# Rebuilding the prologue of a four-layer expert kernel: loads in pieces, first-sample masks, warming matmuls

### What is the reference?

```python
def _L0(x, y, weight, mask, bias):          # first linear: weights mixed per sample, G = 8, O = T = 256
    masked_w = weight * mask[None, :, :]
    w_bot = jnp.einsum('bg,got->bot', y, masked_w)
    return jnp.einsum('bnt,bot->bno', x, w_bot) + bias
def _L1(x, ...):                            # SwiGLU, one expert per sample, hidden 512
    expert = jnp.argmax(opcode_onehot, axis=-1)
    ...
    hidden = jax.nn.silu(up) * gate
    out = jnp.einsum('bsh,bdh->bsd', hidden, wd) + bd[:, None, :]
    return out
x = x + _L0(x, cond_8, ...)
x = x + _L1(x, cond_8, ...)
x = x + _L2(x, cond_8, ...)                 # GeGLU, top 2 of 8 experts and a shared one, hidden 1024
x = x + _L3(x, cond_8, ...)                 # linear with low-rank parts mixed per sample
```

### What does the change do?

The mixing weights come in six pieces in place of four, with the mask in two halves and an identity tile between them; x of sample 0 comes in two halves and the first expert chunk in two tiles. The small operands come in one transfer. VectorE masks only the first sample's weights in the prologue, adds the identity to them (so that the linear layer's product holds the residual, and x isn't added), and the seven other samples' raw mixtures are copied out of PSUM by VectorE and ScalarE, to be masked one sample at a time in the walk. Without a residual to add, `xs_hi` and `xs_lo` of sample 0 are made straight from PSUM with the bias, and x is written later (`keep_first_input`). The products of the first tile have an order of their own, with finer waits. Six matmuls on a zeroed tile stand ahead of TensorE's work. The normalising of the routing weights moves from the end of the prologue to the last SwiGLU sample.

```diff
+OWN_GROUPS = CT * 4
+QUARTER = DIM // GROUP // 4
+MIX_PIECES = ((0, 2), (2, 4), (4, 8), (8, 12), (12, 14), (14, 16))
+WARMING = 6
...
+        own_banks = (ps_first, ps_second, ps_first, ps_out)
+        def own_bank(g):
+            return own_banks[g // CT][:, g % CT, :]
+        def own_rows(g):
+            q = g // CT
+            return slice(q * QUARTER * GROUP, (q + 1) * QUARTER * GROUP)
+        def own_copy_places(g):
+            return (own_w[:, g % CT, 1:, own_rows(g)].rearrange("p b (r s) -> p r b s", s=GROUP),
+                    own_bank(g).rearrange("p (r b s) -> p r b s", r=QUARTER, b=BATCH)[:, :, 1:, :])
...
-            sp.dma_start(cond[:, :, :], cond_in).then_inc(cond_landed, 16)
-            quarter = DIM // GROUP // 4
-            for i in range(4):
-                sp.dma_start(mix_w[:, quarter * i:quarter * (i + 1), :],
-                             mix_w_in[:, quarter * i:quarter * (i + 1), :]).then_inc(mix_w_landed[i], 16)
-                if i == 0:
-                    sp.dma_start(mask[:, :, :], mask_in).then_inc(mask_landed, 16)
-            sp.dma_start(x[:, 0], x_in[0]).then_inc(x_landed[0], 16)
+            def load_mix_w(i):
+                rows = slice(*MIX_PIECES[i])
+                sp.dma_start(mix_w[:, rows, :], mix_w_in[:, rows, :]).then_inc(mix_w_landed[i], 16)
+            def load_mask(m):
+                columns = slice(m * P, (m + 1) * P)
+                sp.dma_start(mask[:, :, columns], mask_in[:, :, columns]).then_inc(mask_landed[m], 16)
+            for i in range(3):
+                load_mix_w(i)
+            sp.dma_start(eye[:, :], eye_in).then_inc(eye_landed, 16)
+            load_mask(0)
+            load_mix_w(3)
+            for c in range(CT):
+                sp.dma_start(x[:, 0, c, :], x_in[0, :, c, :]).then_inc(x0_landed[c], 16)
+            load_mask(1)
+            load_mix_w(4)
+            load_mix_w(5)
...
-            load_swiglu(0, 0)
+            e = expert(0, 0)
+            for n in range(CHUNK):
+                tile = slice(n * TILE_W, (n + 1) * TILE_W)
+                sp.dma_start(raw_chunk[:, 0, tile], swiglu_w_in[e, 0][:, tile])\
+                  .then_inc((first_tile_landed, raw_landed[0])[n], 16)
+            sp.dma_start(swiglu_bias[:, 0, :], swiglu_bias_in[e]).then_inc(bias_landed[0], 16)
+            sp.dma_start(raw_chunk[:, 1, :], swiglu_w_in[e, 1]).then_inc(raw_landed[1], 16)
...
+                    if layer == SWIGLU and is_at(b, 0) and j == 1:
+                        pe.wait_ge(own_copied_act, (4, 2)[n])
...
+            def own_products(g, rows):
+                c = g % CT
+                bank = own_bank(g)
+                for r in rows:
+                    at = r % QUARTER
+                    last = pe.matmul(bank[:, at * P:(at + 1) * P], mix_w[:, r, c * P:(c + 1) * P],
+                                     mixer[:, :, :].rearrange("p b s -> p (b s)"), start=True, stop=True)
+                return last
+            def first_linear():
+                def product(m, c, w, x_part, start=False, stop=False):
+                    return pe.matmul(ps_mix[:, m, :], w[:, c, m * P:(m + 1) * P], x_part[:, c, :],
+                                     start=start, stop=stop)
+                pe.wait_ge(wm_lo_done, 1)
+                for c in range(CT):
+                    pe.wait_ge(xm_hi_done, c + 1)
+                    product(0, c, wm_hi, xm_hi, start=c == 0)
+                    product(0, c, wm_lo, xm_hi)
+                    pe.wait_ge(xm_lo_done, c + 1)
+                    last = product(0, c, wm_hi, xm_lo, stop=c == CT - 1)
+                last.then_inc(mix_done, 1)
+                pe.wait_ge(wm_hi_done, 2)
+                for c in range(CT):
+                    product(1, c, wm_hi, xm_hi, start=c == 0)
+                    product(1, c, wm_hi, xm_lo)
+                pe.wait_ge(wm_lo_done, 2)
+                for c in range(CT):
+                    last = product(1, c, wm_lo, xm_hi, stop=c == CT - 1)
+                last.then_inc(mix_done, 1)
+            def first_products():
+                def product(n, c, w, x_part, start=False, stop=False):
+                    at = (n * CT + c) * P
+                    return pe.matmul((ps_first, ps_second)[n][:, 0, :], w[:, 0, at:at + P], x_part[:, 0, c, :],
+                                     start=start, stop=stop)
+                pe.wait_ge(own_copied_act, 3)
+                pe.wait_ge(ring_hi_done, 1)
+                pe.wait_ge(xs_hi_done, 1)
+                product(0, 0, ring_hi, xs_hi, start=True)
+                product(1, 0, ring_hi, xs_hi, start=True)
+                pe.wait_ge(first_tile_lo, 1)
+                product(0, 0, ring_lo, xs_hi)
+                pe.wait_ge(xs_lo_done, 1)
+                product(0, 0, ring_hi, xs_lo)
+                pe.wait_ge(xs_hi_done, 2)
+                product(0, 1, ring_hi, xs_hi)
+                product(0, 1, ring_lo, xs_hi)
+                pe.wait_ge(first_tile_lo, 2)
+                product(1, 0, ring_lo, xs_hi)
+                pe.wait_ge(xs_lo_done, 2)
+                product(0, 1, ring_hi, xs_lo, stop=True).then_inc(first_done, 1)
+                product(1, 0, ring_hi, xs_lo)
+                product(1, 1, ring_hi, xs_hi)
+                product(1, 1, ring_lo, xs_hi)
+                product(1, 1, ring_hi, xs_lo, stop=True).then_inc(second_done, 1)
+            pe.wait_ge(warm, 1)
+            for _ in range(WARMING):
+                pe.matmul(ps_mix[:, 0, 0:P], hidden[:, 0, 0:P], hidden[:, 0, 0:P], start=True, stop=True)
             pe.wait_ge(mixer_ready, 1)
-            quarter = DIM // GROUP // 4
-            for g in range(OWN_GROUPS):
-                q, c = divmod(g, CT)
-                pe.wait_ge(mix_w_landed[q], 16)
-                wait(pe, own_ready, g - 3)
-                bank = (ps_first, ps_second)[g % 2][:, g // 2 % 2, :]
-                for r in range(quarter):
-                    last = pe.matmul(bank[:, r * P:(r + 1) * P], mix_w[:, q * quarter + r, c * P:(c + 1) * P],
-                                     mixer[:, :, :].rearrange("p b s -> p (b s)"), start=True, stop=True)
-                last.then_inc(own_made, 1)
-            mixed_linear(0, 0)
-            pe.wait_ge(own_ready, OWN_GROUPS)
-            hidden_products(SWIGLU, 0, 0, 0)
+            for i, (start, end) in enumerate(MIX_PIECES):
+                pe.wait_ge(mix_w_landed[i], 16)
+                q = start // QUARTER
+                for c in range(CT):
+                    g = q * CT + c
+                    if q == 2:
+                        pe.wait_ge(own_copied_dve, c + 1)
+                        pe.wait_ge(own_first, 1)
+                    last = own_products(g, range(start, end))
+                    if end % QUARTER == 0:
+                        last.then_inc(own_made, 1)
+            first_linear()
+            first_products()
...
-            act.dma_start(mixer_parts[:, :], mixer_parts_in).then_inc(mixer_parts_landed, 16)
-            act.dma_start(mix_bias[:, :], mix_bias_in).then_inc(linear_bias_landed, 16)
-            act.dma_start(base_bias[:, :], base_bias_in).then_inc(linear_bias_landed, 16)
+            act.dma_start(params[:, :], params_in).then_inc(params_landed, 16)
...
+                if layer == 0:
+                    act.wait_ge(own_masked, b)
...
+                    if layer == SWIGLU and is_at(b, 0) and j == 0:
+                        copy_own(6)
+                        copy_own(7)
...
+                    if layer == SWIGLU and is_at(b, 0) and j == 0:
+                        for c in range(CT):
+                            keep_first_input(c)
...
-            for m in range(CT):
-                if m == 1:
-                    split_mix_x(0, 0)
-                act.wait_ge(own_ready, OWN_GROUPS // CT * (m + 1))
+            def copy_own(g):
+                act.wait_ge(own_first, g // CT + 1)
+                to, bank = own_copy_places(g)
+                act.activation(to, bank, ACT.Copy).then_inc(own_copied_act, 1)
+            def first_mix_w(m):
+                act.wait_ge(own_first, 2 * (m + 1))
                 columns = slice(m * P, (m + 1) * P)
-                act.activation(wm_hi[:, :, columns], own_w[:, :, 0, columns], ACT.Copy)\
-                   .then_inc(wm_hi_done, 1)
-            split_weights(SWIGLU, 0, 0, 0)
-            split_input(SWIGLU, 0, 0)
+                act.activation(wm_hi[:, :, columns], own_w[:, :, 0, columns], ACT.Copy).then_inc(wm_hi_done, 1)
+            def first_mix_x(c):
+                act.wait_ge(x0_landed[c], 16)
+                act.activation(xm_hi[:, c, :], x[:, 0, c, :], ACT.Copy).then_inc(xm_hi_done, 1)
+            def first_input(c):
+                act.wait_ge(mix_done, c + 1)
+                act.activation(xs_hi[:, 0, c, :], ps_mix[:, c, :], ACT.Identity, bias=mix_bias[:, c:c + 1])\
+                   .then_inc(xs_hi_done, 1)
+            def keep_first_input(c):
+                act.wait_ge(xs_lo_done, c + 1)
```

(157 more changed lines are left out.)

### What did one profiled run look like?

The page is one execution under the profiler, slowest core; times in us unless marked ns, Lnnn a source line. Parts: engine busy times, 40 slices in busy tenths (PEclk is TensorE's granted clock), DMA queues, the critical chain, the costliest instruction groups (busy, mean ns, idle before and its releaser), DMA issues.

```text
span 985.4 us, 11779 instructions
## 1 busy us (share of the span) xinstructions
PE 973.4 (99%) x4312; PEld 806.1 (82%) x4312; DVE 583.8 (59%) x824; ACT 449.1 (46%) x707; POOL 0.2 (0%) x4
## 2 busy tenths in 40 slices
PE   6999999999999999999999999999999999999998
PEld 5888888888888888888888888888888888888886
DVE  6778777776555555555555555555455555555554
ACT  3555556444443444444444444444344434444442
POOL 0000000000000000000000000000000000000000
PEclk9999999999999999999999999999999999999999
DMA  8521222221312111221112112111211121111101
GB/s 331 216 96 66 97 67 94 96 97 36 124 65 86 65 65 65 72 78 65 65 54 71 65 69 76 64 65 65 86 65 65 65 85 65 65 65 65 33 1 43
DMA packets 17414, 78.15 MB, mean 79 GB/s; under 512 B 3408, under 2 KB 3664, under 8 KB 17360
## 3 DMA queue, kind: packets, MB, share of 16 engines
q1 hardware_dynamic: 16928, 77.41, 22.5%
q10 hardware_dynamic: 432, 0.01, 0.0%
HBM read 73.23 MB, written 4.19 MB: 79 GB/s over the span
## 4 chain that ended last, share of the span: by engine, by line
PE 98%; DVE 1%; DMA 0%; ACT 0%; issue 0%; SPq 0%
PE ps_first L321 10%; PE ps_second L323 10%; PE ps_first L323 10%; PE ps_first L322 10%; PE ps_second L322 10%; PE ps_second L321 10%; PE ps_out L323 10%; PE ps_out L322 10%; PE ps_out L321 10%; PE ps_mix L321 2%; PE ps_mix L323 2%; PE ps_mix L322 2%; DMA raw<-mix_w_in 0%; PE ps_first L418 0%; DVE own_w L826 0%; PE ps_second L418 0%
## 5 line engine op out<-in xcount | busy, mean ns | idle before, releaser
L557 ACT ACTIVATE hidden_hi<-hidden 128x512 fp32r<-128x512 f32 x224 | 141.7, 632 | 335.5 <-DVE hidden L732 201.6
L653 DVE TENSOR_TENSOR hidden_lo<-hidden,hidden_hi 128x512 fp32r<-128x512 f32 x224 | 155.1, 693 | 156.5 <-ACT hidden_hi L557 156.5
L732 DVE SCALAR_TENSOR_TENSOR hidden<-ps_second,top_w,gated 128x512 f32<-128x512 f32 x128 | 96.1, 751 | 160.6 <-PE ps_second L323 159.6
L548 ACT ACTIVATE gated<-ps_first 128x512 f32<-128x512 f32 x192 | 114.7, 598 | 159.3 <-PE ps_first L323 159.2
L653 DVE TENSOR_TENSOR ring_lo<-raw,ring_hi 128x768 fp32r<-128x768 f32 x160 | 153.2, 957 | 6.0 <-ACT ring_hi L525 0.3
L525 ACT ACTIVATE ring_hi<-raw 128x768 fp32r<-128x768 f32 x160 | 133.0, 832 | 0.0
L321 PE MATMUL ps_first<-xs_hi,ring_hi 128*128 128x512 f32 x320 | 124.6, 389 | 1.7 <-DVE xs_lo L653 1.7
L323 PE MATMUL ps_second<-xs_hi,ring_lo 128*128 128x512 f32 x320 | 124.5, 389 | 0.0
L323 PE MATMUL ps_first<-xs_hi,ring_lo 128*128 128x512 f32 x320 | 124.5, 389 | 0.0
L323 PE MATMUL ps_out<-hidden_hi,ring_lo 128*128 128x512 f32 x320 | 124.5, 389 | 0.0
L322 PE MATMUL ps_first<-xs_lo,ring_hi 128*128 128x512 f32 x320 | 124.5, 389 | 0.0
(11 more groups left out here) (91 smaller groups left out, 1222.9 us busy)
## 6 DMA issues: line engine op xcount, KB each, us to landing
raw<-geglu_w_in SPq DMA_DIRECT2D x64, 768.0 KB, 4.3
raw<-swiglu_w_in SPq DMA_DIRECT2D x16, 768.0 KB, 4.4
out<-x SPq DMA_DIRECT2D x7, 512.0 KB, 3.0
raw<-shared_w_in SPq DMA_DIRECT2D x4, 768.0 KB, 4.7
x<-x_in SPq DMA_DIRECT2D x1, 2560.0 KB, 13.5
raw<-mix_w_in SPq DMA_DIRECT2D x4, 512.0 KB, 6.0
x<-x_in SPq DMA_DIRECT2D x3, 512.0 KB, 9.5
out<-x SPq DMA_DIRECT2D x2, 256.0 KB, 2.1
```

The source lines that it names most:

```text
L548: act.activation(gated[:, j % 2, :], ps_first[:, j % 2, :], ACT.Gelu_apprx_tanh)\
L557: act.activation(hidden_hi[:, j % 2, :], hidden[:, j % 2, :], ACT.Copy).then_inc(hid_hi_done, 1)
L653: return dve.tensor_tensor(out_lo, whole, hi.bitcast(F32), ALU.subtract)
L732: last = dve.scalar_tensor_tensor(out=to, in0=second, scalar=top_w[:, b, k:k + 1], in1=gate, op0=ALU.mult, op1=ALU.mult)
```

### How fast was the old version?

| | |
|---|---|
| measured, median of 3 | 987.47 us |
| profiled execution, its own time | 987.22 us |
| its span | 985.4 us |
| PE busy | 973.4 us (99%), 4312 matmuls |
| DVE busy | 583.8 us (59%) |
| ACT busy | 449.1 us (46%) |
| DMA, 0 to 25 us | about full from 5 us on |
| PE idle ended by waits | 5.8, 1.7, 1.0 and 0.2 us |

### What happened to the run time?

Run time stayed within half a per cent, down by 0.37%.

The changed kernel takes 984.24 us (median of 6 runs, 983.12 to 984.87) against 987.76 us of the kernel before in the same session: 3.52 us less, a ratio of 0.9963 with a 95% interval of 0.9950 to 0.9976. It is faster, by about half of what was forecast. The span of the profiled execution went from 985.4 to 982.2 us.

What follows compares the result with a forecast made beforehand. TensorE bounds the walk, so only the prologue, then bounded by DMA and ScalarE, can gain: first-tile products end near 16.8 us, not 24.0, about 7.2 us less, with 0.6 given back. Forecast 980.9 us, between 979.2 and 983.2.

Steps and rivals of the forecast that it cites:

- only the prologue can give time: TensorE is busy the whole 5.00 us from 25 to 30 us, so only time ahead of 21.18 us can be gained.
- VectorE's eight masks set the pace of the mixing before: Old prologue: after TensorE's start at 5.82 us, VectorE's masks of 0.69 us each set the pace, ending at 16.81 us.
- the last mixing matmuls end near 11.2 us, with DMA as the bound: Changed prologue: loads bound the mixing, whose last matmuls end near 11.2 us, after the last piece's data at about 10.5 us.
- The landing: Prologue loads: the 2.9 MB that the last mixing piece needs are in at about 10.5 us, at 414 GB/s.
- the warming matmuls count for nothing: Ahead of the mixing: the six warming matmuls lie where TensorE waits for data anyway; no gain counted.
- ScalarE has eleven steps of about 6.5 us in a row: Changed prologue: from about 8.4 us splits, copies and first inputs, 0.4 to 0.8 us each, run until near 14.9 us.
- about 0.6 us is given back: First walk tiles: ScalarE's two more copies and x writes, and a VectorE mask, may make the third tile's weights late once.
- The masks of single samples in the walk: SwiGLU walk: later masks, one of about 0.7 us per sample, should hide under TensorE.
- The strongest way to the other side: SwiGLU walk: masks and copies push VectorE over TensorE's pace, some 1 us per sample, about 989.5 us; slower by over 0.2%: 0.03.

### Why was the prediction wrong in size and right in direction?

The main cause of the measured gain of 3.5 us (987.76 to 984.24 us) is the shorter tail behind the last mixing matmul. From the start of the first linear layer to the second SwiGLU tile it took 8.88 us before and takes 5.98 us now, 2.90 us less; at the linear layer of sample 1, behind the third tile, 2.35 us of them are left. Masking only the first sample there and dropping the residual step make this together: with both undone the tail was 8.74 us and the kernel took 986.53 us, only 1.31 us under the kernel before of the same session, where the changed kernel lies 3.52 us under it. With the masks alone undone it took 986.03 us (1.26 us under, tail 7.85 us), and with the residual alone 984.79 us (2.50 us under, tail 7.60 us).

The second part is the earlier start of the mixing, 4.73 us in place of 5.82; with the old loads put back it started at 5.55 us and the kernel took 984.88 us (2.96 us under). The starts show this part; the times alone don't, as the two intervals overlap. Both parts give 4.11 us by the second tile, and 0.95 us of them are given back in the walk, the loop over the tiles.

Point by point:

- **That only the prologue can give time**: right. From the second tile on TensorE is never idle for more than 0.23 us in either trace, and from the low-rank product on both kernels take the same 800.8 us.
- **That VectorE's eight masks set the pace of the mixing before**: wrong. TensorE ran from 5.82 us to 15 us without a break, at half pace at first; VectorE was the bound only behind it, where TensorE waited for the rest of the second weight half and for that of the input.
- **That the last mixing matmuls end near 11.2 us, with DMA as the bound**: this is the step that failed, and it is nearly the whole miss. The linear layer started at 13.95 us, about 2.8 us later. In the changed kernel's trace the bound was TensorE: from 4.73 us on it worked through the 64 mixing instructions without a break, first at 0.21 us each, then at 0.11. I had charged it only with the matmuls behind the last landing. For the same reason ScalarE's steps, which the forecast had start at 8.4 us and which its sum runs through, began at 11.24 us, when the second group of mixtures was there:

```profile
11.24 0.42 ACT L730 ACTIVATE wm_hi<-own_w 128x256 fp32r<-128x256 f32 x1 [3.00 <-DVE own_w L1007]
```

  The landing was put too early as well, at 10.5 us, with all loads at 414 GB/s. The last piece was the eleventh transfer in SyncE's queue; it was issued at 6.2 us only and took 6.0, so it landed at 12.2 us, and between 5 and 10 us the kernel moved 352 GB/s:

```profile
L272 SPq DMA_DIRECT2D raw<-mix_w_in x6: 392/487/600, 0.7 to 6.2; - x6
...
DMA to landing us min/median/max: 3.5/5.6/6.0
...
5.00:10.00 5.00, 5.00 (x28) 5.00 (x29) 3.11 (x25) 1.74 (x3) 0.00 (x0) 1.00 0.99 352
```

  (The first two lines are the view of the transfers of the mixing weights in the kernel after: durations of the issue, first and last start, then the time to landing. The third is a stretch of its time: busy time of TensorE, its weight loads, VectorE, ScalarE and GpSimd, the granted clock, the DMA share and GB/s.) With the last piece's eight instructions at 0.11 us the landing alone would have ended the mixing at about 13.1 us, an estimate. In the one trace in which TensorE had full pace from the first mixing instruction, with the residual put back, it did wait for loads, last until 11.34 us for the piece before the last, and began the linear layer at 13.15 us. By this some 1.9 us of the miss would have come from the loads in any case, and TensorE's pace added the other 0.8 us. With nine warming matmuls in place of six the linear layer also started at 13.15 us (the kernel took 983.18 us), there without a wait for any piece.
- **That the warming matmuls count for nothing**: nearly right for the changed kernel's own trace, but for the wrong reason. They end at about 4.0 us, and the mixing, 0.8 us later, ran at half pace until about 9 us; without any the second tile started 0.23 us later and the kernel took 984.45 us. I had counted nothing because I took TensorE to wait for data, when its pace was part of the bound.
- **That ScalarE has eleven steps of about 6.5 us in a row**: the length was right, 6.6 us from 11.24 to 17.84 us. They ran beside TensorE, which waited 0.3 us at most for them.
- **That about 0.6 us is given back**: mis-sized. The third tile's weights came late as foreseen, behind ScalarE's two writes of x, and some 0.5 us went there. What I had not priced is the normalising: its eight steps fill VectorE from 156.90 to 158.61 us in the last SwiGLU sample, and TensorE loses 0.40 us there. The chain of the trace runs through these steps; no run puts them back alone. The masks of single samples in the walk did hide.
- **The strongest way to the other side**, a loss in each SwiGLU sample, didn't come: from the linear layer of sample 1 to that of sample 7 the two kernels take the same 114.24 us.

On the clock: the view by stretch shows a granted clock of 1.00 all through this prologue, but the mixing instructions follow one another at 0.21 us and later at 0.11 us, a ratio of about 2, which fits the two levels of 1.2 and 2.4 GHz. The Trainium skill ("TensorE: Matmul & The Clock Gate", Part 1, What's actually happening) says that the array starts at 1.2 GHz, that activity brings it to 2.4, and that the number of slow matmuls differs from run to run. The traces agree: the warming instructions start at 0.21 us each, and full pace came at about 9 us in the changed kernel but with the first mixing instruction at 4.71 us in the kernel with the residual put back, whose steps up to there are the same.

The runs of the changed kernel itself lie near 983.2 us (two), 983.8 (one) and 984.8 us (three). Whether such a lottery of up to 0.8 us makes this spread is open. The kernel without warming spreads over 1.3 us and the kernel before over 2.1 us (23 runs of one session), so the spread by itself says nothing of the warming.

### What carries over to other kernels?

Price each engine's whole work in a prologue at the pace that it has there, and not only what lies behind the last landing; here 64 TensorE instructions at 0.21 and 0.11 us were the bound that a sum by loads had left out. The time to win behind a serial start is in the steps between the last product of one stage and the first of the next: defer whatever the first unit of work doesn't need, and look for the order in the queue of the engine that gets late. Whatever is deferred has to be put where that engine has slack: by the trace, eight tiny steps in front of a critical one cost 0.4 us at sample 7.

### What did the runs show of the hardware?

- The same six warming matmuls, 1.03 to about 4.0 us and then 0.7 to 1.6 us of pause, left the next 4 to 5 us of mixing at half pace in four traces and gave full pace from the first mixing instruction in a fifth. Nine, with no pause behind them, gave full pace from about 7.0 us and 983.18 us, the lowest median, though not clear of the changed kernel's. No run tells whether the pause or the length of the warming matters.
- A granted clock of 1.00 in the profile doesn't mean full pace in the first microseconds: between 5 and 10 us it stood at 1.00 while the instructions came 0.21 us apart until about 9 us.
- The small operands (46 KB) issued together with the first mixing piece took 3.65 us to land, and were later than the piece itself, whose time to landing was 3.5 us; the 12 KB of before landed in 2.0 us. With a first piece twice as large and the mask behind it they took 4.5 us, and the step that needs them came 0.8 us later still. The start of the mixing hangs on them in the changed kernel.
- One figure stays open: how often the six warming matmuls catch. It was one trace of five, each of another kernel with the same code up to the mixing or, in one, with other loads.
